# Attention: one ring of three PSUM banks for the block maxima and the small matmuls

### What does this kernel compute?

```python
xn = group_norm(x, gn_w, gn_b)
qkv = jnp.einsum('oc,bchw->bohw', qkv_w, xn) + qkv_b[None, :, None, None]
qkv = qkv.reshape(B, 3, nh, hd, H * W)
q, k, v = (qkv[:, 0], qkv[:, 1], qkv[:, 2])
attn = jnp.einsum('bhcd,bhce->bhde', q, k) * C ** (-0.5)
attn = jax.nn.softmax(attn, axis=-1)
out = jnp.einsum('bhde,bhce->bhcd', attn, v).reshape(B, C, H, W)
out = jnp.einsum('oc,bchw->bohw', proj_w, out) + proj_b[None, :, None, None]
return out + xn
```

### What does the change do?

The ring gets three banks, and `misc` is gone: the four small jobs take banks of the ring. `RingLayout` works out, when the program is built, which bank each use gets: the one that comes first in `order` and isn't held. The final sums, the output projection and the next head's projection hold their bank until their last reader; on release the bank goes to the end of `order`. Each bank has its own semaphore of uses freed; one semaphore counts matmuls into any bank. The waits of the next head's projection for the normalised output and for the output projection's reader are replaced by the wait for its bank. The list of maxima per step and the order of the instructions stay as they are.

```diff
+BANKS = 3
+class RingLayout:
+    def __init__(self):
+        self.at, self.count, self.uses = {}, 0, [0] * BANKS
+        self.order, self.held = list(range(BANKS)), []
+    def put(self, what, hold=False, counted=True):
+        bank = [b for b in self.order if b not in self.held][0]
+        self.order.remove(bank)
+        self.order.append(bank)
+        self.uses[bank] += counted
+        self.at[what] = (self.count, bank, self.uses[bank])
+        self.count += 1
+        if hold:
+            self.held.append(bank)
+    def release(self, what):
+        if what in self.at:
+            bank = self.at[what][1]
+            self.held.remove(bank)
+            self.order.remove(bank)
+            self.order.append(bank)
...
-        S, A, O, M = pst("scores", [128, 4, CH]), pst("ring", [128, 2, CH]), pst("out_acc", [128, CH]), pst("misc", [128, CH])
+        S, A, O = pst("scores", [128, 4, CH]), pst("ring", [128, BANKS, CH]), pst("out_acc", [128, CH])
...
+        def layout(h, c, more, before):
+            lay = RingLayout()
+            for j, e in enumerate(ring(h, c, more)):
+                share = shares(e)
+                for what in share[0] + share[1]:
+                    lay.put(what)
+                if j == ROWS_AT and (c < LAST or prepped(h, more)):
+                    lay.put("rows", counted=False)
+                for what in share[2]:
+                    lay.put(what)
+                if before and j == FIN:
+                    lay.put("fin", hold=True)
+                if before and j == PROJ and before[0] == HEADS - 1:
+                    lay.put("proj", hold=True)
+                if j == PREP and prepped(h, more):
+                    lay.put("prep", hold=True)
+                for what in share[3]:
+                    lay.put(what)
+                for k, what in ((NUM, "fin"), (ADD, "proj"), (LO, "prep")):
+                    if j == k:
+                        lay.release(what)
+            return lay
...
-            def entry(what, nh, nc_):
+            def room(lay, what, counted=True):
+                pe.wait_ge(ring_free[lay.at[what][1]], rc.room(lay, what, counted))
+                return A[:, lay.at[what][1], :]
+            def consumed(lay, what):
+                pe.wait_ge(ring_free[lay.at[what][1]], rc.freed(lay, what))
+            def entry(lay, what, nh, nc_):
                 kind, n = what
-                bank = A[:, rfr.n % 2, :]
-                pe.wait_ge(ring_free, rfr.next())
+                bank = room(lay, what)
...
                         if j == PREP and prepped(h, more):
-                            if before:
-                                pe.wait_ge(ao_done, aod.value())
-                                if before[0] == HEADS - 1:
-                                    pe.wait_ge(pj_done, pjd.value())
-                            prep((h + 1) % HEADS, c)
+                            prep(lay, "prep", (h + 1) % HEADS, c)
```

More of the change, by code:

```diff
@@ L202, with __init__, issued, room @@
 ADDS = len(SUMMED) - 1
+BANKS = 3
[18 more added lines that the diff above has]
+            self.order.append(bank)
+class RingCount:
+    def __init__(self):
+        self.mm, self.use = Tally(), [Tally(1) for _ in range(BANKS)]
+    def issued(self, lay, what):
+        return self.mm.value(lay.at[what][0] + 1)
+    def room(self, lay, what, counted=True):
+        return self.use[lay.at[what][1]].value(lay.at[what][2] - counted)
+    def freed(self, lay, what):
+        return self.use[lay.at[what][1]].value(lay.at[what][2])
+    def advance(self, lay):
+        self.mm.n += lay.count
+        for u, k in zip(self.use, lay.uses):
+            u.n += k
+    def per(self, lays):
+        return [(self.mm, sum(l.count for l in lays))] + [(u, sum(l.uses[b] for l in lays)) for b, u in enumerate(self.use)]
 def attention(nc, X, t):
@@ L250, in ring @@
             return at
-        ringed = lambda h, c, more: sum(len(x) for x in ring(h, c, more))
         prepped = lambda h, more: h < HEADS - 1 or more
-        RING = sum(ringed(h, c, True) for h in range(HEADS) for c in range(CPB))
+        shares = lambda e: [e[0:1], e[1:2], e[2:3], e[3:]] if len(e) != 1 else [[], e, [], []]
+        def layout(h, c, more, before):
[20 more added lines that the diff above has]
+            return lay
+        lays = {(h, c, more): layout(h, c, more, (h - (c == 0), 0) if h + c > 0 else None) for h in range(HEADS) for c in range(CPB) for more in (True, False)}
+        tail, prologue = RingLayout(), RingLayout()
+        for what in ("fin", "proj"):
+            tail.put(what)
+        for what in [("v", g) for g in range(ET // 4)] + [("prep", c) for c in range(CPB)] + [("max", n) for n in range(ABLK)]:
+            prologue.put(what)
+        prologue.put("rows", counted=False)
+        lay_of = lambda h, c, more: lays[h, c if isinstance(c, int) else 1, more]
+        batch_lays = [lays[h, c, True] for h in range(HEADS) for c in range(CPB)] + [tail]
         CHUNKS = HEADS * CPB
@@ L302, in _ @@
         def _(dve):
-            for s, k in ((ring_free, 2), (exp_done, 2), (pv_done, 2 * SLOTS), (sum_done, ADDS), (o_copied, 1), (pj_done, 1), (primed, 1)):
+            for s, k in ((ring_free[0], 1), (ring_free[1], 1), (ring_free[2], 1), (exp_done, 2), (pv_done, 2 * SLOTS), (sum_done, ADDS), (o_copied, 1), (primed, 1)):
                 nc.vector.memset(M4[:, 0:1], 0.0).then_inc(s, k)
@@ L307, in _, with taken, entry @@
             dve.wait_ge(ready, 2)
-            rmm, rfr, ppm, hid = Tally(), Tally(2), Tally(), Tally()
-            ms, mr, rsd, pj, pv = Tally(), Tally(), Tally(), Tally(), Tally(2 * SLOTS)
-            def entry(what):
+            rc, hid = RingCount(), Tally()
+            ms, rsd, pv = Tally(), Tally(), Tally(2 * SLOTS)
+            def taken(lay, what):
+                dve.wait_ge(ring_mm, rc.issued(lay, what))
+                return A[:, lay.at[what][1], :], ring_free[lay.at[what][1]]
+            def entry(lay, what):
                 kind, n = what
-                bank = A[:, rmm.n % 2, :]
-                dve.wait_ge(ring_mm, rmm.next())
+                bank, free = taken(lay, what)
                 if kind == "max":
-                    nc.vector.reduce_max(M8[:, n % DT, n // DT:n // DT + 1], bank, AX.X).then_inc(ring_free, 1)
+                    nc.vector.reduce_max(M8[:, n % DT, n // DT:n // DT + 1], bank, AX.X).then_inc(free, 1)
                 else:
@@ L320, in entry, with split_low, row_max @@
                     nc.vector.tensor_copy(VS[:, 0:HEADS - 1, 4 * n:4 * n + 4, :].rearrange("p h t c -> p t h c"), quad[:, :, 0:HEADS - 1, :])
[L321 to L325, removed]
+                    nc.vector.tensor_copy(VN[:, 4 * n:4 * n + 4, :], quad[:, :, HEADS - 1, :]).then_inc(free, 1)
+            def split_low(lay, what, h, c):
+                bank, free = taken(lay, what)
                 dve.wait_ge(hi_done, hid.next())
                 qs, ks = QS[h % 2], KS[h % 2]
[L328 to L332, removed]
+                nc.vector.scalar_tensor_tensor(qs[64:96, cols(c)], bank[0:32], t.qk_b[0:32, h:h + 1], qs[0:32, cols(c)], ALU.add, ALU.subtract)
+                nc.vector.scalar_tensor_tensor(ks[32:64, cols(c)], bank[64:96], t.qk_b[64:96, h:h + 1], ks[64:96, cols(c)], ALU.add, ALU.subtract).then_inc(free, 1)
+            def row_max(lay, nh, nc_):
+                dve.wait_ge(ring_free[lay.at["max", ABLK - 1][1]], rc.freed(lay, ("max", ABLK - 1)))
                 nc.vector.reduce_max(M4[:], M8[:], AX.X).then_inc(m_step, 1)
@@ L337, in row_max, with finish @@
                 nc.vector.scalar_tensor_tensor(MC[:, :, 1], M4[:], -1.0 / MROW, MC[:, :, 0], ALU.mult, ALU.subtract).then_inc(m_cols, 1)
-                dve.wait_ge(m_rows, mr.next())
-                nc.vector.tensor_copy(QS[nh % 2][96:98, cols(nc_)], M[96:98, :]).then_inc(m_ready, 1)
-            def finish(j, b, h, c):
+                bank, _ = taken(lay, "rows")
+                nc.vector.tensor_copy(QS[nh % 2][96:98, cols(nc_)], bank[96:98]).then_inc(m_ready, 1)
+            def finish(lay, j, b, h, c):
                 if j == NUM:
+                    bank, free = taken(lay, "fin")
                     dve.wait_ge(rs_done, rsd.next())
-                    nc.vector.tensor_tensor(AO[rows(h), cols(c)], M[0:HD, :], RS[:], ALU.mult).then_inc(ao_done, 1)
+                    nc.vector.tensor_tensor(AO[rows(h), cols(c)], bank[0:HD], RS[:], ALU.mult).then_inc(free, 1)
                 if j == ADD and h == HEADS - 1:
-                    dve.wait_ge(pj_mm, pj.next())
+                    bank, free = taken(lay, "proj")
                     xc = X[:, bass.ds(b * HW + c * CH, CH)]
-                    nc.vector.scalar_tensor_tensor(xc, M[:], t.out_b[:, 0:1], xc, ALU.add, ALU.add).then_inc(pj_done, 1)
+                    nc.vector.scalar_tensor_tensor(xc, bank, t.out_b[:, 0:1], xc, ALU.add, ALU.add).then_inc(free, 1)
             def batch(b, more):
                 def chunk(h, c, q, before):
```

(113 more changed lines are left out.)

26 lines of the change are left out of this document (6 added, 20 removed).

### What did one profiled run look like?

One profiled execution on the slowest core, in us unless ns is written; L12 is line 12 of the kernel. 1 busy time (PEld: TensorE's weight loads), 2 busy tenths in 40 slices (PEclk: granted clock), 3 DMA queues, 4 the chain that ended last, 5 costly groups with the idle time before them and its releaser, 6 DMA issues. The chain is left out here.

```text
span 7017.3 us, 90983 instructions
## 1 busy us (share of the span) xinstructions
PE 5913.1 (84%) x24940; PEld 1852.4 (26%) x24940; DVE 5416.9 (77%) x6674; ACT 4001.8 (57%) x4755; POOL 4799.4 (68%) x3312
## 2 busy tenths in 40 slices
PE   4999988999989899989899999667877878787778
PEld 1222222222222222222222222222323323232335
DVE  5777776777777677777777777479989999998986
ACT  2666655666656566666566666445555555555533
POOL 1888877778877788877788788236656566666651
PEclk7999999999999999999999999878988888898889
DMA  1000000000000000000000000023333333333321
GB/s 52 0 1 0 0 1 1 1 1 0 1 1 0 1 1 0 1 1 0 1 0 0 1 0 0 7 100 126 123 125 121 126 124 124 125 122 126 121 88 48
DMA packets 80618, 293.20 MB, mean 42 GB/s; under 512 B 6741, under 2 KB 8704, under 8 KB 79872
## 3 DMA queue, kind: packets, MB, share of 16 engines
q1 hardware_dynamic: 78988, 289.68, 12.0%
q10 hardware_dynamic: 1396, 0.70, 0.0%
HBM read 279.87 MB, written 10.49 MB: 41 GB/s over the span
## 5 line engine op out<-in xcount | busy, mean ns | idle before, releaser
L292 POOL TENSOR_TENSOR prob_sums<-prob_sums,probs 128x512 f32<-128x512 f32 x2560 | 3255.4, 1272 | 834.0 <-ACT probs L424 670.6
L317 DVE TENSOR_REDUCE block_max<-ring 128x1 f32<-128x512 f32 x4096 | 2621.5, 686 | 799.9 <-PE ring L456 791.6
L424 ACT ACTIVATE probs<-scores,qk_scale 128x1024 f32<-128x1024 f32 x2048 | 2215.5, 1112 | 1571.0 <-PE scores L478 1520.3
L456 PE MATMUL ring<-k_stack,q_stack 96*128 96x512 f16 x4096 | 1603.9, 392 | 348.9 <-DVE block_max L317 214.7
L1096 POOL TENSOR_TENSOR l_state_c<-l_state,l_bc_rows 128x1024 f32<-128x1024 f32 x512 | 1205.9, 2355 | 844.2 <-DVE l_state L1067 843.0
L492 PE MATMUL out_acc<-probs,v_tiles 128*32 128x512 f32 x8192 | 1490.4, 613 | 18.4 <-POOL prob_sums L292 18.1
L478 PE MATMUL scores<-q_stack,k_stack 98*128 (+1 forms) x4096 | 1413.1, 386 | 35.8 <-issue 9.4
L884 PE MATMUL l_y_acc<-l_state_c,l_ident 128*128 128x512 f32 x2048 | 1095.6, 672 | 295.7 <-POOL l_state_c L1096 295.4
L493 PE MATMUL out_acc<-probs,ones_sq 128*1 128x512 f32 x2560 | 1324.3, 599 | 0.0
L1067 DVE TENSOR_TENSOR_SCAN l_state<-l_decay,l_h_in 128x1024 f32<-128x1024 f32 x512 | 1169.4, 2284 | 20.2 <-ACT l_decay L981 7.9
L456 PEld LDWEIGHTS ring<-k_stack,q_stack 96*128 (+1 forms) x4096 | 395.7, 97 | 2122.5 <-DVE block_max L317 1758.6
(11 more groups left out here) (219 smaller groups left out, 3955.6 us busy)
## 6 DMA issues: line engine op xcount, KB each, us to landing
l_bc_rows<-l_bc_dram SPq DMA_DIRECT2D x256, 1024.0 KB, 5.2
x_all<-in_x SPq DMA_DIRECT2D x4, 2048.0 KB, 15.0
out<-out_tile SPq DMA_DIRECT2D x32, 256.0 KB, 2.0
l_bc_dram<-l_bc_rank SPq DMA_DIRECT2D x32, 64.0 KB, 1.6
conv_wt<-in_l_wt SPq DMA_DIRECT2D x1, 576.0 KB, 3.9
conv_wr<-in_l_wr SPq DMA_DIRECT2D x1, 576.0 KB, 4.9
qk_w<-in_qk_w ACTq DMA_DIRECT2D x1, 256.0 KB
l_w_in<-in_l_w_in SPq DMA_DIRECT2D x1, 256.0 KB
```

The costliest lines, as they stand in the source:

```text
L292: nc.gpsimd.tensor_tensor(PA[:, q, :], src(0) if i == 0 else PA[:, q, :], src(e), ALU.add).then_inc(sum_done, 1)
L317: nc.vector.reduce_max(M8[:, n % DT, n // DT:n // DT + 1], bank, AX.X).then_inc(ring_free, 1)
L424: nc.scalar.activation(P[:, j % NP, :, :], S[:, 2 * (j % 2):2 * (j % 2) + 2, :], ACT.Exp, scale=t.qk_scale[:, 1:2]).then_inc(exp_done, 1)
L456: m = nc.tensor.matmul(bank, QS[nh % 2][0:96, bass.ds(nc_ * CH + (n % DT) * 128, 128)], KS[nh % 2][0:96, (n // DT) * CH:(n // DT + 1) * CH ...
```

### How fast was the old version?

| what | value |
|---|---|
| time, median of 3 runs | 7019.67 us (7015.59 to 7023.86) |
| the profiled execution | 7019.29 us, span 7017.3 us |
| TensorE matmul busy, whole span | 5913.1 us, 84% |
| VectorE busy | 5416.9 us, 77% |
| GpSimd busy | 4799.4 us, 68% |
| ScalarE busy | 4001.8 us, 57% |
| 4096 reductions of a maximum, VectorE | 2621.5 us, 686 ns each |
| 2560 additions of exponentials, GpSimd | 3255.4 us, 1272 ns each |

### What was expected?

TensorE was taken to set attention's pace, busy 3656 of 4040 us. Gaps of 154 us and longer waits of 50 us made 204 us, less 15 us coming back: 6830 us, range 6725 to 6950.

### Did it help?

The edit saved 3.5% of the run time.

The changed kernel takes 6777.15 us (median of 4 runs, 6771.72 to 7138.03) against 7017.98 us before; the ratio is 0.9653, 95% interval 0.9634 to 0.9672, so it is 241 us faster. The profiled execution took 6779.30 us, its span is 6777.4 us. The attention stage makes all of the difference: the last score matmul starts 239.7 us earlier on the trace's time axis, and what follows is as long as before.

The account below looks back on a forecast made before the run.

Parts of the forecast that it names:

- Four steps (0, 2, 3 and 12): Attention, per chunk: a third bank removes one 0.3 us gap in each, 1.2 us per chunk, 154 us over 128 chunks.
- steps 6 and 10: Attention steps with a bank held for the sums or the next head's projection: two banks as before, no gain counted.
- steps 4 and 9: Attention: the wait only moves from the third maximum to the small matmul behind it, so no gain was counted.
- Longer waits, behind the normalisation and the split: Attention: a quarter of 207 us of waits on maxima goes, where VectorE comes late from normalisation or split: 50 us.
- Some comes back through GpSimd and ScalarE: Attention: fewer gaps bring TensorE closer to GpSimd's additions and ScalarE's exponentials; 15 us subtracted from the gain.
- The strongest case for slower, small matmuls queued behind unread maxima (7085 us): Attention steps 4 and 9: small matmuls wait longer, each chunk loses about 0.5 us net; 7085 us, chance of slower 0.08.

### Why was the prediction right in direction and where its terms were off?

The prediction said that attention is paced by TensorE with short gaps hidden in its busy time, that a third bank for the maxima removes those gaps, and that the kernel falls from 7020 to 6830 us (6725 to 6950). It fell to 6777.15 us. **The main cause is the one forecast: with a third bank TensorE no longer stands behind a maximum that VectorE hasn't read, in five of the nine steps of a chunk where it did, and for less time in a sixth.** With all of the new code but the maxima kept to two banks and the small matmuls (see below) to the third, the kernel took 6996.09 us; opening the third bank to them and to the prologue's projections is worth the remaining 219 of 241 us. In the trace the last maximum before a value slot came 0.51 us behind the matmul before it in steps 3, 4 and 9 of the chunk's 16 steps and comes 0.22 us behind it now, and a plain chunk (one that neither begins nor ends a head) falls from 32.58 to 30.92 us. The Trainium skill has the rule (Perfetto Trace Analysis, Matmuls): independent groups of matmuls should rotate through different PSUM banks, so that reading one overlaps with filling the next. The trace agrees, with the 0.51 and 0.22 us above. Both kernels use all eight banks; what changed is who may use which.

In the words below, a value slot is a group of matmuls that multiply exponentials by values, the split is the reading of the next head's projection by ScalarE and VectorE, and a small matmul is one of the four jobs that had the bank `misc`. Sums are over all 128 chunks.

Step by step:

- *Four steps (0, 2, 3 and 12) have three banks and lose a gap of 0.3 us each, 154 us in all; steps 6 and 10 keep theirs.* Right in the mechanism. The maximum that waited in steps 0, 2 and 3 came 0.82, 0.43 and 0.51 us behind the matmul before it and comes 0.22 us behind it now. Step 0's gap was twice the forecast one: 74 us where 38 were counted. Step 12 is told below. Those of steps 6 and 10, which fall while a bank is held, kept their 0.42 and 0.51 us, as forecast.
- *In steps 4 and 9 the wait only moves from the third maximum to the small matmul behind it.* Wrong: both lose their 0.29 us, 72 us over the kernel. The small matmul comes behind a value slot that takes 0.99 us and one more maximum, and in that time VectorE has read the oldest maximum. From the maximum before it to the small matmul it is 0.32 and 0.23 us, before as after. A wait that lies behind other work on the same engine is paid only for what is left over.
- *Longer waits, behind the normalisation and the split, give 50 us more.* Mis-sized. Steps 0 and 12 gave 160 us, 77 of which were counted as gaps above, so 83 us stand against the 50. None came from the normalisation: steps 6 and 7, behind it, are as long as before. Step 12 gave 86 us, because its last maximum needed the split and one reduction done before, and now needs the split only (from the slot to it, 2.62 to 1.82 us). Of these 86, 17 us came also with the maxima kept to two banks, so they aren't the third bank's. The forecast also took 2368 for the length of the queue's waits; it is their number, and their sum was 1649.8 us. Its own sum didn't use them.
- *Some comes back through GpSimd and ScalarE, 15 us.* The engines were named and the size was wrong: some 107 us came back. The scores of step 2 now wait for ScalarE's first exponential, 0.28 us a chunk or 35 us. The other 72 us are GpSimd's. Step 0's 0.60 us and step 12's 0.80 us bring TensorE to the last value slot before GpSimd's sum is there; the time ahead of the slot grows from 0.32 to 0.92 us. With one of GpSimd's last seven additions of a chunk left out the kernel took 6694.89 us, 82 us less, and the 0.92 us fell to 0.31. With one left out earlier in the chunk it took 6775.88 us. So it isn't GpSimd's load (83% of the window) but the seven additions, 1.34 us each, that follow the last exponential for which GpSimd stands idle, that of step 11. The forecast had read busy time, where the chain from that exponential to the slot had to be read; on it 0.8 us were to spare.
- *The prologue* was left out of the sum. Its eight projections no longer follow one another through a single bank: 5.8 us apart before, 2.1 after, and the first score comes 30.6 us sooner in the traces. With that waiting order put back alone, the kernel took 6795.59 us, 18 us more.
- *The strongest case for slower, small matmuls queued behind unread maxima (7085 us),* didn't occur: in plain chunks the final sums and the projection follow the matmul before them as closely as before. What could have made the kernel slower was another thing, the order in which banks come back. With a released bank left in its old place, three banks took 7193.69 us, 176 us more than two and one apart: TensorE takes its list in order, and the first maximum of step 12 then stood for 2.46 us behind the split.

So the terms missed on both sides. By the traces some 142 us came on top of the forecast (40 in steps 0, 2, 3 and 12, 72 in steps 4 and 9, 30 in the prologue), and some 92 us more than the 15 forecast went back to GpSimd and ScalarE; what remained was a further 53 us. That the two sides cancel in part is luck: with the first alone the time would have been near 6690 us, below the range (an estimate from these sums).

### What carries over to other kernels?

Where short and long readers share a ring, a slow reader's bank should go to the back, so that the next user in program order gets the bank whose reader is due first. Here the extra bank was worse than none without that: 7193.69 us against 7017.98 us with two banks for the maxima and one apart, and 6777.15 us with the order kept right. When gaps on the pacing engine go, look for the next chain that ends at one of its waits and measure its slack in the trace from the last input it stands idle for to the wait, not from busy shares: here 0.8 us to spare against 1.4 us of gaps removed ahead of it. To test such a chain, shorten it behind its last input; an instruction taken out ahead of an idle stretch (6775.88 us, as with all of them) tells only that there was idle time.

### What did the runs show of the hardware?

A wait of 2.46 us on TensorE could halve its clock. With the released bank left in place, the granted clock was 1.00 in the 5 us ahead of such a wait and 0.50 in the 3.7 us behind it (2.4 and 1.2 GHz), the spacing of 512-column f16 matmuls 0.40 to 0.42 instead of 0.22 us, and a value slot took 1.86 instead of 0.99 us; that happened in 67 of 72 plain chunks, and in the 5 others a wait as long left the clock at 1.00. The Trainium skill says (TensorE: Matmul & The Clock Gate, What's actually happening) that the array runs at 1.2 GHz when it has been idle and at 2.4 GHz when it has been busy; the granted clock here agrees with both levels. It makes a long wait dearer than it looks: 6.02 us on average for a step that takes 4.8 at full clock. The prologue shows both levels too: with TensorE idle for 3.76 us ahead of each projection the granted clock was 0.50 and a projection took 2.07 us, with 0.97 us idle ahead of it 1.00 and 1.12 us.

In the prologue, 32 reductions of a maximum one after another start 0.61 and 0.79 us apart in turn with two banks (22.19 us for all 32) and 0.60 us apart with three (19.22 us for 32), though the profile has one of them at 0.69 us either way. So with its bank filled ahead, a reduction seems to start before the profiled end of the one before; with two banks every other one has to wait for its matmul. This gives 3 us of the 30.6 that the prologue got shorter.
